# Unread identity products in TensorE's waits, from the last unit to the start of a mixture of experts

## What was changed

`spin` issues n products of the bf16 identity with itself, its 128 columns repeated four times to 512 moving columns, into one bank of `ps`. No instruction reads the result. 80 of them are put into TensorE's stream: 9 between the steps of the last three units, 55 in the agents' stage, 16 in the mixture before and after `turn_x(0)`. The bank is one that nothing in use holds at that place. Two waits come with them: 12 spins go after the second score (`scored`, 2), when both rows in bank 0 have been read, and the last 20 after the second output row has been added, for which DVE's second row now adds one to a new semaphore, `added`.

```diff
--- before.py
+++ after.py
@@ -612,6 +612,13 @@
     nc.tensor.matmul(out, x_hi, w_lo, start=False, stop=False)
     return nc.tensor.matmul(out, x_lo, w_hi, start=False, stop=stop)
 
+
+
+def spin(nc, g, bank, n):
+
+    row = g["identb"][:].rearrange("p (a c) -> p a c", a=1).to_broadcast([P, NQ, P])
+    for _ in range(n):
+        nc.tensor.matmul(g["ps"][:, bank, :], g["identb"][:], row, start=True, stop=True)
 
 
 def attention_and_ffn(nc, g, ins):
@@ -1105,18 +1112,24 @@
                         output_text(b)
             one, two, three = parts
             turn_unit(one)
+            spin(nc, g, 7, 3)
             turn_unit(two)
+            spin(nc, g, 7, 2)
             rotate(one)
+            spin(nc, g, 7, 1)
             turn_unit(three)
             rotate(two)
             agent_sums(0)
             agent_sums(1)
             rotate(three)
             turn_q(one)
+            spin(nc, g, 2, 1)
             ternary(one)
             turn_q(two)
+            spin(nc, g, 2, 1)
             ternary(two)
             turn_q(three)
+            spin(nc, g, 2, 1)
             ternary(three)
             for u in (*range(2, LAST), *parts):
                 agent_sums(u)
@@ -1634,6 +1647,7 @@
         sums_read = sem("e_sums_read")
         sums_turned = sem("e_sums_turned")
         text_done = sem("e_text_done")
+        added = sem("e_added")
         w_rounded = sem("e_w_rounded")
         later_in = sem("e_later_in")
 
@@ -1695,6 +1709,7 @@
 
         @block.tensor
         def _(pe):
+            spin(nc, g, 0, 2)
             pe.wait_ge(sums_read, 1)
             for c in range(FC):
                 mm = nc.tensor.matmul(ps[:, 5, c * B:(c + 1) * B], arow[:, c * P:(c + 1) * P], fold[:, 0:B],
@@ -1705,6 +1720,7 @@
                 mm = nc.tensor.matmul(ps[:, 4, 0:D], acol[:, c, :], g["kv"][:, 0, c, :],
                                       start=c == 0, stop=c == FC - 1)
             mm.then_inc(pe_done, 1)
+            spin(nc, g, 0, 4)
             pe.wait_ge(act_done, 1)
             for c in range(FC):
                 mm = nc.tensor.transpose(ps[:, 5, c * B:(c + 1) * B], ex[0:B, c * P:(c + 1) * P], ident[0:B, 0:B])
@@ -1714,27 +1730,34 @@
                 mm = nc.tensor.matmul(ps[:, 6, 0:D], attn_t[:, c, :], g["kv"][:, 1, c, :],
                                       start=c == 0, stop=c == FC - 1)
             mm.then_inc(pe_done, 1)
+            spin(nc, g, 0, 2)
             pe.wait_ge(dve_done, 5)
             pe.wait_ge(sel_ready, 3)
             spread(w8)
+            pe.wait_ge(scored, 2)
+            spin(nc, g, 0, 12)
             pe.wait_ge(scored, NI)
             for t in range(2):
                 nc.tensor.transpose(ps[0:B, 7, t * P:t * P + P], score[:, t:2 * B:2], ident[:])
+            spin(nc, g, 0, 3)
             pe.wait_ge(text_done, 1)
             for t in range(NI - 2 * B):
                 mm = nc.tensor.matmul(ps[0:B, 7, L:T], score_text[:, t, :], fold[:],
                                       start=t == 0, stop=t == NI - 2 * B - 1)
             mm.then_inc(pe_done, 1)
+            spin(nc, g, 0, 7)
             pe.wait_ge(dve_done, 8)
             for t in range(2):
                 nc.tensor.matmul(ps[:, 4, t * B:(t + 1) * B], pr[:, t * P:t * P + P], diag[:], start=True, stop=True)
             pe.wait_ge(act_done, 4)
             nc.tensor.matmul(ps[:, 4, 2 * B:3 * B], pr_text[:].rearrange("b q r -> b (q r)"), diag[:],
                              start=True, stop=True).then_inc(pe_done, 1)
+            spin(nc, g, 0, 1)
             pe.wait_ge(dve_done, 9)
             for i in range(NI):
                 mm = nc.tensor.matmul(ps[strip(i), 5, 0:D], pt[:, i, :], x3[:, i, :], start=i < NQ, stop=i >= NI - NQ)
             mm.then_inc(pe_done, 1)
+            spin(nc, g, 0, 2)
             pe.wait_ge(dve_done, 12)
             for c in range(FC):
                 mm = nc.tensor.matmul(ps[:, 6, c * B:(c + 1) * B], pxs[:, c * P:(c + 1) * P], fold[:, 0:B],
@@ -1745,8 +1768,11 @@
                 mm = nc.tensor.matmul(ps[:, 7, 0:D], px[:, c, :], g["kv"][:, 2, c, :],
                                       start=c == 0, stop=c == FC - 1)
             mm.then_inc(pe_done, 1)
+            spin(nc, g, 0, 2)
             pe.wait_ge(dve_done, 14)
             spread(av)
+            pe.wait_ge(added, 1)
+            spin(nc, g, 0, 20)
 
         @block.scalar
         def _(act):
@@ -1822,8 +1848,10 @@
             dve.wait_ge(dve_done, 11)
             for i in range(NI):
                 dve.wait_ge(spread_done, 3 if i < B else 4)
-                nc.vector.scalar_tensor_tensor(out=hres[:, i, :], in0=spread_of(i), scalar=tok[:, i:i + 1],
-                                               in1=hres[:, i, :], op0=ALU.mult, op1=ALU.add)
+                row = nc.vector.scalar_tensor_tensor(out=hres[:, i, :], in0=spread_of(i), scalar=tok[:, i:i + 1],
+                                                     in1=hres[:, i, :], op0=ALU.mult, op1=ALU.add)
+                if i == 1:
+                    row.then_inc(added, 1)
 
 
 def phase_cd(nc, g, ins, out):
@@ -2150,7 +2178,9 @@
                 mm.then_inc(y_done, 1)
 
             pe.wait_ge(steps, 2)
+            spin(nc, g, 5, 12)
             turn_x(0)
+            spin(nc, g, 5, 4)
             for b in range(NGR):
                 if b + 1 < NGR:
                     turn_x(b + 1)
```

## The program it belongs to

```python
h = token_mixer(x)                            # windowed weights exp(w_bias), output product, layer norm
h = concatenate([h, txt], axis=1)
h = h + linear_attention(norm(h))             # 8 heads, decayed state, gate
h = h + ternary_ffn(norm(h))                  # Hadamard turn, 4-bit activations, ternary weights
h = h + agents(norm(h))                       # below
h = h + mixture(norm(h))                      # 8 experts, 2 per row, and a shared gated MLP
# agents: q, k, v = x @ w_qkv.T
agent = einsum('bnc,c->bn', q, w_conv1)
a = softmax(einsum('bn,bnc->bc', agent * scale, k))
w = softmax(einsum('bc,bnc->bn', a, v))
out = softmax(agent[:, :, None]) * einsum('bn,bnc->bc', w, v)[:, None, :]
```

## Baseline

| what | us |
|---|---|
| median of 3 executions | 694.28 (693.92 to 697.61) |
| the profiled execution | 695.29 |
| its span in the trace | 693.5 |
| PE busy | 578.4 (83%) |
| DVE busy | 446.0 (64%) |
| ACT busy | 259.8 (37%) |
| POOL busy | 212.9 (31%) |

### Profiler output for the unedited kernel

The page is one execution under the profiler, slowest core; times in us unless marked ns, Lnnn a source line. Parts: engine busy times, 40 slices in busy tenths (PEclk is TensorE's granted clock), DMA queues, the critical chain, the costliest instruction groups (busy, mean ns, idle before and its releaser), DMA issues. The chain is left out here.

```text
span 693.5 us, 10750 instructions
## 1 busy us (share of the span) xinstructions
PE 578.4 (83%) x3633; PEld 460.5 (66%) x3633; DVE 446.0 (64%) x1062; ACT 259.8 (37%) x545; POOL 212.9 (31%) x291
## 2 busy tenths in 40 slices
PE   4889857789999999988988967652999799999883
PEld 4566535658686768777777755331779699998782
DVE  1388897576877777778887868548768442232156
ACT  1512212335262636354554434500431055555410
POOL 2336455121010111011111112833101377777600
PEclk9999986799999999999999986565899899999997
DMA  6211011100000000000000051401200133333376
GB/s 198 88 46 46 30 61 47 46 1 1 1 1 1 2 1 1 1 1 1 1 1 1 1 172 56 115 0 46 76 17 1 38 99 107 102 106 100 94 226 197
DMA packets 27441, 36.97 MB, mean 53 GB/s; under 512 B 4542, under 2 KB 22783, under 8 KB 27391
## 3 DMA queue, kind: packets, MB, share of 16 engines
q1 hardware_dynamic: 23166, 24.78, 11.7%
q0 software_dynamic: 4224, 11.54, 5.3%
HBM read 25.95 MB, written 10.35 MB: 52 GB/s over the span
## 5 line engine op out<-in xcount | busy, mean ns | idle before, releaser
L611 PE MATMUL ps<-b_x_hi,wa_hi 128*128 128x288 f32 x192 | 59.8, 311 | 7.0 <-DVE w1raw L1307 3.0
L1532 POOL TENSOR_TENSOR c_rstd<-c_ve,mhalf 128x2 f32<-128x2 f32 (+2 forms) x20 | 13.4, 671 | 154.5 <-DVE c_ve L510 154.5
L2460 DVE TENSOR_TENSOR w1raw<-ps,w1raw 128x192 f32<-128x192 f32 x43 | 15.4, 358 | 68.6 <-ACT w1raw L2261 67.0
L612 PE MATMUL ps<-b_x_lo,wa_hi 128*128 128x288 f32 x192 | 58.3, 303 | 0.0
L613 PE MATMUL ps<-b_x_hi,wa_lo 128*128 128x288 f32 x192 | 58.0, 302 | 0.0
L2520 POOL DMA_INDIRECT kv<-x_rows,r_src_i x43 | 41.7, 970 | 28.4 <-DVE r_src_i L2382 11.1
L2147 PE MATMUL ps<-w,w1raw 96*128 x172 | 44.7, 382 | 1.2 <-ACT w1raw L2273 1.2
L1578 POOL TENSOR_TENSOR w1raw<-w1raw 128x288 f32<-128x288 f32 x16 | 15.3, 978 | 97.7 <-DVE w1raw L1307 97.7
L1168 ACT CAST b_y_hi<-b_yt 128x256 fp32r<-128x256 f32 x32 | 12.8, 399 | 86.5 <-DVE b_yt L1289 86.5
L611 PEld LDWEIGHTS ps<-b_x_hi,wa_hi 128*128 128x128 f32 x192 | 37.6, 196 | 10.0 <-DVE w1raw L1307 4.4
L1301 DVE TENSOR_TENSOR w1raw<-ps,decay 128x1024 f32<-128x1024 f32 x32 | 38.6, 1206 | 7.9 <-PE ps L967 7.9
(11 more groups left out here) (380 smaller groups left out, 1614.6 us busy)
## 6 DMA issues: line engine op xcount, KB each, us to landing
d_x_hi<-y_rows SPq DMA_DIRECT2D x18, 256.0 KB, 4.1
w1raw<-in_W_t SPq DMA_DIRECT2D x8, 384.0 KB, 5.9
x_rows<-w1raw SPq DMA_DIRECT2D x6, 384.0 KB, 2.5
a_xt<-in_x_t SPq DMA_DIRECT2D x8, 256.0 KB, 3.4
a_xfl<-in_x_flat SPq DMA_DIRECT2D x8, 256.0 KB, 2.7
out<-hres SPq DMA_DIRECT2D x16, 128.0 KB, 3.7
w<-in_W_t SPq DMA_DIRECT2D x8, 192.0 KB, 4.1
w1raw<-in_Ws_t SPq DMA_DIRECT2D x1, 768.0 KB, 10.5
```

The costliest lines, as they stand in the source:

```text
L611: nc.tensor.matmul(out, x_hi, w_hi, start=start, stop=False)
L612: nc.tensor.matmul(out, x_hi, w_lo, start=False, stop=False)
```

## On the chip

Run time went down by 0.51%.

The changed kernel takes 692.79 us as the median of 16 executions (691.25 to 694.87); the kernel before, 695.38 beside it. The ratio is 0.9949, 95% interval 0.9928 to 0.9970: about 3.5 us faster, between 2.1 and 5.0. The profiled execution took 692.38, its span 690.6 (693.5 before).

What follows compares the result with a forecast made beforehand. TensorE's lower clock in long low stretches from 423 to 491 and the agents' serial ladder were taken to bound it; 0.6 + 1.9 + 2.3 = 4.8 us off gave 690.5 profiled, 689.5 as median; range 685.5 to 693.5.

Steps and rivals of the forecast that it cites:

- the lower clock over most of the 36 records: Sign of being wrong: the lower clock over the agents' stage's 36 records with `x3`, expected near 2.4 us at full clock.
- The last unit: 9 spins in PE's waits keep the clock full past 423; VectorE's 0.57 us stand goes: gain 0.6, bounds 0 and 1.
- PE then stands some 3 to 4 us: Before the agents' stage: the shorter sums group leaves PE standing without a spin, so the stage begins at the lower clock.
- The rule of the Trainium skill on transposes: Transposes do not count as busy for the clock; by it the last unit gives nothing, sum 4.2 instead of 4.8.
- The agents' stage: 55 spins from `arow` to the mixture: −0.6 + 0.5 + 0.45 − 0.8 + 0.3 + 2.06 = 1.9 us gain; upper bound 4.2.
- ACT and POOL are idle or off the ladder there: Agents' stage: no other queue is touched, and ScalarE and POOL hold up nothing on its serial ladder; no us charged.
- The overruns of the 3 and 7 spins: Agents' stage: after a clock fall during VectorE's score rows, these spins overrun their waits, costing 0.8 us.
- Border and mixture: 20 + 12 + 4 spins; one fall at the border, then faster turns and gate products: gain 2.3, bounds 0 and 3.0.
- Outside the sum: The clock fall at 543, behind the routing, is untouched but may come out shorter or longer: ±1.6 us for the range.
- full clock throughout: Rival: the empty stretches are too short to lower the clock; gain 7.8 us, time 686.5, chance 0.18.
- Slower by spins at half: Rival: the 20 + 12 border spins run at half clock, delaying the first turn by 2.4 us; 698.7, chance 0.04.
- products with the identity don't raise the clock: Rival: products with a weight nearly all zeros may not raise the clock at all; 698.7, chance 0.03.

Runs made afterwards that it cites:

- the fuller score stretch: Changed kernel with 23 instead of 12 spins during VectorE's scores and 10 instead of 7 before the products with `diag`: 688.37 us, ratio 0.9897.
- the fuller ones: Changed kernel with every TensorE stand over 1 us from last unit to experts filled, `diag` on ScalarE: 684.94 us, ratio 0.9853 to the kernel before.

## Review

### Why the prediction was right, and where it was not

The direction and the size up to the routing were right (5.1 us against 4.8), the total too hopeful: 692.8 against 689.5, inside the range. That 5.1 lies so near 4.8 is partly luck: the stage gave 0.7 less than counted and the mixture 0.7 more, and inside the stage a first half 1.3 better hid a second half 2.0 worse. One of the prediction's own signs of being wrong came, the lower clock over most of the 36 records. By its steps:

- The last unit: 0.9 for 0.6. VectorE's stand went, as said. "PE then stands some 3 to 4 us" was wrong: it stood 1.81 and 0.60, with four records between, and the stage began at the **full** clock. So the 4 spins cost nothing, and up to the first score the stage gained 1.7 where I had counted 0.35 (−0.6 + 0.5 + 0.45).
- The rule of the Trainium skill on transposes ("TensorE: Matmul & The Clock Gate", Part 4) would have made the last unit worth nothing. The clock held over that stretch and 0.9 was gained; whether transposes count is not shown by it, since the spins lay between them.
- The agents' stage: 1.2 for 1.9. The fall in the 2.6 us left behind the 12 spins came as counted (the stand was 2.70). The step that failed is "ACT and POOL are idle or off the ladder there": POOL's splits held VectorE's `diag` for 2.95 us, PE stood 1.75 behind the 7 spins, the clock fell a second time, and of the 2.06 us counted for the 36 records 0.6 came.
- The overruns of the 3 and 7 spins were counted at 0.8. In the changed kernel `diag` was late enough to hide them; with `diag` on ScalarE they showed, at 1.4. The bound of 2.0 for all overruns should have been 2.3: of the last two pairs of spins only one was counted.
- Border and mixture: 3.0 for 2.3. One fall at the border and a rise by the first turn, as said; even the first turn cost little (1.01 us). In the three profiles with these spins where the clock passed the border (diag on ScalarE, the fuller score stretch, the spins behind the routing) it fell later, among the mixture's products, and the stretch gained 1.6 (32.19 or 32.20) instead of 3.0.
- Outside the sum: the fall behind the routing, put at ± 1.6, cost 1.3. It is the largest part, but not most, of the 3.3 us between forecast and result; the stretch with spins there gave back 3.9. The base added 1.1 to it: the kernel before stood at 695.4 in 16 executions, not at the 694.3 that I started from.
- The 0.5 us between the expert rows and the end have no cause shown; other profiles took 141.1 to 144.1 us there.

The rivals: full clock throughout did not come with these counts, and did with the fuller ones (684.9). Slower by spins at half did not come, since the 32 spins at the border began at the full clock. That products with the identity don't raise the clock is refuted: it rose between 454.00 and 454.50, in a stretch where PE ran the last of 3 spins, a few small products and then nothing but spins.

### What to carry to other kernels

Filling some of TensorE's stands here moved the falls of its clock to others still unfilled (423, 440 and 471 before; 450.75, 457.5 and 474.5 after); two parts of this change, each alone, gave nothing that could be seen, and the chain of stands filled without a gap gave three times what the change did. A profile is one execution: here the same code took 32.52 and 35.80 us in one stage, so a gain of 1 or 2 us in a stretch needs more than one pair of profiles. Count spins from the stand at the full clock and look at what they cost at half, above all where the thing they cover may get shorter. And before a step is called off the path, look at the length of small steps of VectorE beside long POOL instructions: an 8 by 8 product of 3 us is a wait.

### What the runs showed of the hardware that I had not expected

- One VectorE step of 8 by 8 elements took 0.73 to 2.95 us beside POOL's splits. In all ten profiles that have it on VectorE it ended 0.02 to 0.03 us after the end of a split. On ScalarE it took 0.30.
- The clock's falls and rises kept their places relative to the kernel's own work in two executions of the changed kernel (450.75 to 454.25 with the first turn at 419.91; 449.25 to 452.75 with it at 418.43), but not in a third with the same code up to the routing: with spins only behind it, the clock fell at 455.75, with the first turn at 423.60, and once instead of twice. The fall behind the routing lay at 542.5 before and at 536.0 after, while the work there moved by only 4.7.
- A stand of 1.75 us was followed by a fall (457.5), while with the fuller score stretch one of 2.46 us at the border was passed at the full clock; and the stand of 3.0 us before the join went with a fall before and after the change, but with none in three of the other profiles. The length of a stand alone does not tell.
